# One comparison of two tensors for a group's plain one-hot, and two wider products for the block sums, in the first gather of a graph network kernel

## The chip, the cores and the metric

The kernel runs on one core of a Trainium2 chip, as one program. The metric is the device time of one execution in microseconds (us), as the median of several runs. Engines are named as the profile names them: PE (TensorE, matmul), PEld (its weight loads), DVE (VectorE), ACT (ScalarE), POOL (GpSimd) and SP.

## What is computed

The reference is a two-layer graph model on 3125 nodes with 256 features and 50000 edges, sorted by destination. Each layer adds to the nodes' rows `x` a graph network over the edges and a mixer of the normalised rows, and then a feed-forward part with experts. Cut to what the change touches, the first layer is:

```
xn = layernorm(x)
x  = x + gnn0(xn, src, dst, edge_weight) + mixer0(xn)    # the stage that is changed
x  = x + ffn0(layernorm(x))                              # two experts for all nodes
xn = layernorm(x)
x  = x + gnn1(xn, edge_index) + mixer1(xn)               # the second gather
x  = x + ffn1(x)                                         # 2 of 16 experts per node
```

`gnn0` sums for every node the rows `xn[src]` of its edges, weighted by `edge_weight`, and puts the sum through small linear maps. `gnn1` needs, beside its own sum, how many edges each node has. `mixer0` has a linear map to 768 channels, a batch norm, a second block-diagonal map, then for each of 8 heads of 32 channels and each node `vk = v k^T`, `out = vk q`, divided by `v`. With a sequence length of one that is `v * (sum over the head's channels of k*q-like products)`, so it needs sums over blocks of 32 channels.

## The kernel before

The nodes are 25 tiles of 128. The edges are 98 groups of 512, each held as 4 columns of 128 edges. Groups run from the last to the first, and a group's destinations lie in a window of 80 nodes. For each group of the first gather (a step of the schedule):

- POOL issues 4 indirect DMAs (`read_rows`, L414), one per column, into a ring of 4 groups. It waits for PE to be done with the group four before.
- DVE builds the plain one-hot of the group (`window0`, L1742): 4 columns x 80 places in bf16, one comparison for each column, of `iota` with that column's destination as a scalar per partition. It is done two groups ahead.
- ACT scales each column by the edges' weights (`weigh`, L877), which gives the weighted one-hot in fp32.
- PE multiplies rows by weighted one-hots (`gather_pe`, L427) and ones by plain one-hots (L431), the second for the count of edges. An fp32 product is two instructions of each kind in the trace.
- DVE adds the window's sums to the accumulator (`add_window`, L440), at a start that it reads from a table into a register (L438).

Between the groups, in an order written out by hand (lists of steps such as `SECOND`, `BLOCKS`, `TOTAL`, `DIVIDE`), PE, ACT and DVE do the mixer and the node updates of the tiles. A tile takes about 3.25 groups. On PE, `mixer_conv` (L1189), `mixer_second` (L1201), `mixer_blocks` (L1210 and L1213: sums over blocks of 32 channels, as products with a matrix `blockones`), `mixer_total` (L1219), `mixer_out` (L1224, L1225, L1228), `node_rows` (L1241, L1243) and transposes (L1258). On DVE, `mixer_products` (L1627 to L1632), `mixer_bound` (L1635), `mixer_divide` (L1641 to L1645, of which L1642 is a reciprocal of 512 columns), `node_input` (L1657), `node_output` (L1663, L1664) and, for every few tiles, the parts (L1681, L1699, L1706, L1714). On ACT, `mixer_relu` is L886.

In each step DVE does `add_window` of group g, then `window0` of group g+2, then what it has of the mixer and the nodes. PE waits ahead of step g for the addition of group g-2. After the first gather come the feed-forward part, the second gather (which builds its own one-hot in fp32 at L1920 and is not touched), and the experts.

The schedule's steps of the block sums and of the window stand in these functions:

Of the kernel before, what the change touches and what calls it, by code (L numbers as in the profile page):

```python
# [40 lines left out]
ALU = mybir.AluOpType  # L41
# [4 lines left out]
P = 128  # L46
# [11 lines left out]
C = 4  # L58
# [3 lines left out]
W = 80  # L62
MAXR = -(-N // W)
NA = NP + P
GR = G
# [47 lines left out]
RINGS = (3, 2)  # L113
# [66 lines left out]
def bass_gps_kernel(nc, A, out):  # L180

    with ExitStack() as ctx:
        def sb(name, shape, dt=F32):
            return ctx.enter_context(nc.sbuf_tensor(name, shape, dt))
# [3 lines left out]
        def S(name):  # L188

            if name not in semaphores:  # L190
                semaphores[name] = ctx.enter_context(nc.semaphore(name))
            return semaphores[name]
# [9 lines left out]
        iota = sb("iota", [P, P])  # L202
# [3 lines left out]
        blockones = sb("blockones", [P, P])  # L206
# [4 lines left out]
        def table(k):  # L211
            return tables[:, k, :].rearrange("p (g c) -> p g c", c=C)
# [3 lines left out]
        rel = table(2)  # L216
# [20 lines left out]
        PS = ctx.enter_context(nc.psum_tensor("PS", [P, 8, 512], F32))  # L237
# [5 lines left out]
        def areas(*sizes, start=0):  # L243
            at, found = start, []
            for n in sizes:
                found.append(work[:, at:at + n])
                at += n
            assert at <= NWORK, at
            return found

        def v3(ap, b):
            return ap.rearrange("p (a b) -> p a b", b=b)
# [4 lines left out]
        oh16 = oh16_.bitcast(BF16).rearrange("p (s c w) -> p s c w", s=RINGS[0], c=C)  # L257
# [3 lines left out]
        wc_, bd_, wres_, w1t_, w2t_, brow_, bres_, dw_, bn_, hh_, ks_, sq_, sqsum, oo_, osq_, rr_, ff_, y_, ust_, junk = areas(  # L261
            KD * TD, KQ * P, 4 * D, KD * D, KD * D, 2 * D, D, KQ, 6 * KQ, 20 * P, 2 * P, 2 * KQ * P, P, 4 * P, 4 * P, 8 * P, 3 * P,
            YRING * D, 2 * D, D, start=GATHER)
        wc, bd, wres, w1t, w2t = v3(wc_, TD), v3(bd_, P), v3(wres_, D), v3(w1t_, D), v3(w2t_, D)
        hh = hh_.rearrange("p (s j n) -> p s j n", s=2, j=10)
        ks, sq, oo, osq, ff = (v3(a, P) for a in (ks_, sq_, oo_, osq_, ff_))
# [251 lines left out]
        def slot(u):  # L518

            return PS[:, u % 4, 0:D]  # L520
# [592 lines left out]
        def _(pe):  # L1113
            pe.wait_ge(S("consts"), 14)
            for q, rows in enumerate((sf, rf, wrow)):
                pe.wait_ge(S("tab_rows"), q + 1)
                for j in range(C):
                    ins = nc.tensor.transpose(PS[:, q, j * P:j * P + G], rows[:, j * P:(j + 1) * P], ident[0:G, 0:G])
# [5 lines left out]
            for t in range(T):  # L1124
# [6 lines left out]
                for k in range(KD):  # L1131
                    ins = nc.tensor.transpose(PS[:, t % 2, k * P:(k + 1) * P], MB[:, t, k * P:(k + 1) * P], ident[:, :])
# [72 lines left out]
            def mixer_blocks(o):  # L1205
                pe.wait_ge(S("mix_qv"), o + 1)
                if o > 0:
                    pe.wait_ge(S("mix_o"), o)
                for j in range(2):
                    nc.tensor.matmul(PS[:, 4, j * P:(j + 1) * P], blockones[:, :], hh[:, o % 2, 4 + j, :],  # L1210
                                     start=True, stop=True)
                for j in range(2):
                    ins = nc.tensor.matmul(PS[:, 4, (2 + j) * P:(3 + j) * P], blockones[:, :], ks[:, j, :],  # L1213
                                           start=True, stop=True)
                ins.then_inc(S("mix_blk"), 1)

            def mixer_total(o, bank):
                pe.wait_ge(S("mix_sq"), o + 1)
# [42 lines left out]
            for g in range(STEPS0):  # L1261
                if 2 <= g < GR:
                    pe.wait_ge(S("added"), g - 1)
                for o in range(T):
                    if TOTAL[o] == g:
                        mixer_total(o, PS[:, 5 + g % 2, :])
                    if MIXED[o] == g:
                        mixer_out(o, PS[:, 5 + g % 2, :])
                if g < GR:
                    gather_pe(pe, 0, g)  # L1270
                for t in range(g * SCALED, min((g + 1) * SCALED, T)):
                    scaled_tile(t)
                if g == FACTORS:
                    batch_norm_products()
                if g == FACTORS + 1:
                    batch_norm_sums()
                for o in range(T):
                    if BLOCKS[o] == g:
                        mixer_blocks(o)
                    if SECOND[o] == g:  # L1280
                        mixer_second(o)
                    if CONV[o] == g:
                        mixer_conv(o)
                    if N0[o] == g:
                        node_rows(o)
                    if TURN0[o] == g:
                        turn_part_row(o)
# [4 lines left out]
            for k in range(KD):  # L1292
                ins = nc.tensor.matmul(PS[0:1, 5, 0:E0], ysum[:, k:k + 1], wr[:, k, :], start=k == 0, stop=k == KD - 1)
# [9 lines left out]
            with pe.Fori(0, NCH) as c:  # L1303
# [5 lines left out]
                for u in range(U):  # L1309
                    pe.wait_ge(S("f0_dfree"), slot_free(c * U + u, u))  # L1310
                    for e in range(TOPK):
                        for k in range(4):
                            ins = nc.tensor.matmul(slot(u), f0h[:, e, k, u * P:(u + 1) * P], f0w2[:, e, k, :],  # L1313
                                                   start=(e, k) == (0, 0), stop=(e, k) == (TOPK - 1, 3))
# [25 lines left out]
            for c in range(-(-T // 4)):  # L1340
                if c >= 2:
                    pe.wait_ge(S("dinv_row"), c - 1)
                n = min(4 * P, NP - c * 4 * P)
                nc.tensor.matmul(PS[:, 3 + c % 2, 0:n], ones[:, :], mflat[:, c * 4 * P:c * 4 * P + n],
                                 start=True, stop=True).then_inc(S("dinv_mm"), 1)
# [88 lines left out]
            for c in range(TOPK * NI):  # L1434
                pe.wait_ge(S("f1_high"), c + 1)
                pe.wait_ge(S("f1_both"), c + 1)
                for u in range(U):
                    ins = nc.tensor.matmul(PS[:, 7, 0:2 * NTILE], lows[:, c % 2, u, :],
                                           both[:, c % 2, u, :, :].rearrange("p a n -> p (a n)"),
                                           start=(c, u) == (0, 0), stop=(c, u) == (TOPK * NI - 1, U - 1))  # L1440
# [51 lines left out]
        def _(v):  # L1492
# [6 lines left out]
            for t in range(1, T):  # L1499
                if FIRST[t - 1] < FIRST[t]:  # L1500
                    ins = nc.vector.memset(need[:, FIRST[t - 1]:FIRST[t]], float(t * P - 1))
# [61 lines left out]
            n2, n, lo, hi, ln, fac = (sc[:, k, :] for k in range(6))  # L1563
# [174 lines left out]
                ch(nc.vector.tensor_reduce(out=ysums[:, :, p], in_=XNT[:, :, (T - hi) * P:(T - lo) * P], axis=AX.X, op=ALU.add))  # L1738

            def window0(g):  # L1740
                for j in range(C):
                    ins = nc.vector.tensor_scalar(oh16[:, g % RINGS[0], j, :], iota[:, 0:W], rel[:, GR - 1 - g, j:j + 1], None,  # L1742
                                                  ALU.is_equal)
                ins.then_inc(S("oh16"), 1)

            nc.vector.memset(hb[:, :, D:D + 1], 1.0)
            window0(0)
            window0(1)
            for t in range(SCALED):
                scaled_row(t)  # L1750
            for g in range(STEPS0):
# [9 lines left out]
                if g + 2 < GR:  # L1761
                    window0(g + 2)
# [69 lines left out]
            for e in range(TOPK):  # L1832
                ins = nc.vector.tensor_scalar(f0w2[:, e, :, :], f0w2[:, e, :, :], wexp[:, e:e + 1], None, ALU.mult)
# [199 lines left out]
            for t in range(T):  # L2033
                ins = nc.vector.max(out=top[:, t, :], in_=lg[:, t, :])
            ch(ins)
            for t in range(T):
                ins = nc.vector.max_index(out=topi[:, t, :], in_max=top[:, t, :], in_values=lg[:, t, :])
# [18 lines left out]
            for e in range(E1):  # L2056
                ins = nc.vector.tensor_tensor_scan(out=lg[:, :, e], data0=ones[:, 0:T], data1=cnt[:, :, e],
                                                   initial=0.0, op0=ALU.mult, op1=ALU.add)
# [35 lines left out]
            for c in range(TOPK * NI):  # L2094
                k, at = c // NI, c % NI * U
# [145 lines left out]
```

## Time and profile before

| | us |
|---|---|
| median of 3 runs | 1777.71 |
| lowest, highest | 1771.54, 1782.69 |
| the profiled execution, time | 1775.96 |
| the profiled execution, span | 1774.2 |
| its mean granted clock of TensorE | 0.889 of full |

The span is what the trace covers; the execution's own time is 1.8 us more. The first gather's steps run from about 40 to 610 us of the span. Busy times are those in which an engine has an instruction in work; for PE they are modelled. "issue" is time in which an engine waited for nothing that the profile shows. The chain of waits is followed back from the end of a stretch, at each step to what released it, or to the instruction before it on its engine. In the timeline the bracket says how long the engine was idle ahead of a row, and what ended that.

### The profile page before, as it was taken

The page shows a single profiled execution, that of the slowest core. Times are in us where ns is not written, and L with a number is a line of the kernel's source. Part 1 is how long each engine was busy: PE and PEld are TensorE (multiplying, and loading weights), DVE is VectorE, ACT ScalarE, POOL GpSimd, SP SyncE. Part 2 cuts the span into 40 slices and gives each one's busy share as a digit, 9 for nine tenths or more (in the row PEclk, how much of TensorE's full clock was granted, in tenths as well). Part 3 has the DMA queues.
Part 4 walks back from the last instruction along what each step waited for, and adds up shares of the span by engine and source line. Part 5 has one row for each costly group of instructions (what it writes and reads, how often), then busy time and mean ns, then how long its engine had stood idle before and what let it go on. Part 6 is the DMA issues. An engine that isn't in the chain of part 4 may idle for free.

```text
span 1774.2 us, 28734 instructions
## 1 busy us (share of the span) xinstructions
PE 1462.5 (82%) x9858; PEld 1343.6 (76%) x9858; DVE 984.1 (55%) x2927; ACT 634.0 (36%) x1814; POOL 996.4 (56%) x970
## 2 busy tenths in 40 slices
PE   1999999989898619999589899899888449999950
PEld 1889988988788507777388899889888349999950
DVE  8338778887979751223577763323332473333337
ACT  2445564655564422454422112212111103333322
POOL 3657777767676334000377777777776334555513
PEclk9999999999999759999778779889998669999985
DMA  6323333333232110000333334434343651222243
GB/s 211 110 81 99 99 100 98 103 88 101 79 97 77 48 60 1 15 15 15 121 103 104 104 93 120 120 106 120 105 121 99 235 178 63 73 67 69 70 150 103
DMA packets 87206, 169.33 MB, mean 95 GB/s; under 512 B 20304, under 2 KB 49275, under 8 KB 87070
## 3 DMA queue, kind: packets, MB, share of 16 engines
q0 software_dynamic: 43776, 119.60, 22.8%
q1 hardware_dynamic: 42945, 47.39, 8.1%
q8 instruction: 77, 1.26, 0.3%
q10 hardware_dynamic: 348, 0.60, 0.1%
q14 instruction: 60, 0.48, 0.1%
HBM read 145.82 MB, written 21.70 MB: 94 GB/s over the span
## 4 chain that ended last, share of the span: by engine, by line
PE 63%; DVE 23%; issue 4%; ACT 4%; POOL 1%; DMA 1%; DVEq 1%; SPq 0%; POOLq 0%; ACTq 0%
PE PS L427 16%; PE PS L1458 7%; PE PS L1470 6%; PE PS L1356 5%; PE PS L570 5%; PE PS L1313 5%; PE PS L1374 5%; DVE work L1642 3%; DVE work L1742 2%; PE PS L1189 2%; PE PS L1224 1%; PE PS L1149 1%; DVE big L440 1%; POOL work L414 1%; DVEq L438 1%
## 5 line engine op out<-in xcount | busy, mean ns | idle before, releaser
L414 POOL DMA_INDIRECT work<-xs_table,tables x392 | 383.3, 978 | 300.8 <-issue 298.1
L414 POOL DMA_INDIRECT work<-xn_table,tables x392 | 399.1, 1018 | 182.5 <-issue 136.8
L427 PE MATMUL PS<-work 128*128 128x80 f32 x3136 | 427.5, 296 | 43.4 <-issue 23.1
L427 PEld LDWEIGHTS PS<-work 128*128 128x128 f32 x3136 | 414.5, 212 | 52.6 <-issue 30.0
L440 DVE TENSOR_TENSOR big<-big,PS 128x240 f32 (+1 forms) x196 | 71.0, 362 | 279.1 <-PE PS L427 179.1
L877 ACT ACTIVATE work<-work,tables 128x80 f32<-128x80 bf16 x392 | 109.1, 352 | 137.3 <-DVE work L1742 137.0
L1044 ACT ACTIVATE work<-PS,work 128x128 f32<-128x128 f32 x200 | 56.1, 373 | 225.3 <-PE PS L1356 225.1
L1089 ACT ACTIVATE work<-PS,f0r 128x128 f32<-128x128 f32 x256 | 73.0, 368 | 156.6 <-PE PS L1458 156.6
L1458 PEld LDWEIGHTS PS<-tables,work 128*128 128x128 f32 x1024 | 122.1, 196 | 2.7 <-issue 1.1
L1458 PE MATMUL PS<-tables,work 128*128 128x128 f32 x1024 | 122.4, 279 | 0.7 <-DVE work L2147 0.7
L1470 PE MATMUL PS<-work 128*128 x512 | 119.4, 379 | 0.0
L1356 PE MATMUL PS<-work 128*128 128x128 f32 x800 | 106.5, 297 | 1.7 <-DVE work L1930 1.7
L1356 PEld LDWEIGHTS PS<-work 128*128 128x128 f32 x800 | 104.1, 214 | 1.9 <-DVE work L1930 1.9
L823 POOL DMA_INDIRECT expert_rows<-tables,zeros x64 | 63.1, 986 | 72.8 <-DVE tables L2158 63.2
L1470 PEld LDWEIGHTS PS<-work 128*128 128x128 f32 x512 | 92.3, 190 | 14.2
L570 PE MATMUL PS<-big,work 128*128 x320 | 89.5, 442 | 12.6 <-ACTq L996 12.6
L817 POOL DMA_INDIRECT work<-token_rows,zeros x64 | 62.6, 978 | 61.2 <-PE PS L1448 47.6
L1374 PE MATMUL PS<-work 128*128 128x256 f32 x400 | 94.7, 382 | 1.8 <-ACT work L1044 1.8
L570 PEld LDWEIGHTS PS<-big,work 128*128 128x128 f32 x320 | 62.1, 195 | 39.1 <-issue 15.1
L1313 PE MATMUL PS<-work 128*128 128x256 f32 x400 | 87.6, 380 | 3.5 <-ACT work L579 3.5
L1313 PEld LDWEIGHTS PS<-work 128*128 128x128 f32 x400 | 75.6, 190 | 16.1 <-issue 6.0
L1642 DVE RECIPROCAL work<-work 128x512 f32<-128x512 f32 x25 | 83.8, 3354 | 0.9
(413 smaller groups left out, 2479.1 us busy)
## 6 DMA issues: line engine op xcount, KB each, us to landing
big<-in_f_w SPq DMA_DIRECT2D x1, 8192.0 KB, 25.6
work<-in_f_w SPq DMA_DIRECT2D x1, 8192.0 KB, 34.8
work<-expert_rows SPq DMA_DIRECT2D x5, 1280.0 KB, 11.6
work<-xn_table,tables POOLq DMA_INDIRECT x392
work<-xs_table,tables POOLq DMA_INDIRECT x392
xn_table<-MB SPq DMA_DIRECT2D x5, 640.0 KB, 3.3
xs_table<-MB SPq DMA_DIRECT2D x5, 640.0 KB, 3.3
token_rows<-MB SPq DMA_DIRECT2D x5, 640.0 KB, 4.1
```

Source lines behind the costliest of these rows:

```text
L414: nc.gpsimd.indirect_dma_start(out=gath[:, g % B, j, :], out_offset=None, in_=dram, in_offset=bass.IndirectOffsetOnAxis(ap=idx[:, GR - 1 - ...
L427: ins = nc.tensor.matmul(PS[:, 5 + g % 2, k * W:(k + 1) * W], gath[:, g % B, j, k * P:(k + 1) * P], oh[:, g % RINGS[layer], j, :], start=j ...
L440: nc.vector.tensor_tensor(into, into, v3(PS[:, 5 + g % 2, 0:planes * W], W), ALU.add).then_inc(S("added"), 1)
L570: ins = nc.tensor.matmul(PS[:, 4 + n % 4, 0:HALF], w[k], rhs(k, c * CH + h * HALF), start=k == 0, stop=k == KD - 1)
L877: ins = nc.scalar.activation(oh[:, g % RINGS[0], j, :], oh16[:, g % RINGS[0], j, :], ACT.Copy, scale=ewt[:, GR - 1 - g, j:j + 1])
L1089: ins = nc.scalar.activation(ht[:, n % 2, m, :], PS[:, 2 + n % 2, m * P:(m + 1) * P], ACT.Relu, bias=b1s[:, n % 2, m:m + 1])
L1313: ins = nc.tensor.matmul(slot(u), f0h[:, e, k, u * P:(u + 1) * P], f0w2[:, e, k, :], start=(e, k) == (0, 0), stop=(e, k) == (TOPK - 1, 3))
L1356: ins = nc.tensor.matmul(up_slot(m), g1w1[:, k, m * P:(m + 1) * P], agg[:, o % 3, k, :], start=k == 0, stop=k == KD - 1)
L1374: ins = nc.tensor.matmul(down_slot(event), g1h[:, o % 2, m, :], g1w2[:, m, :], start=m == 0, stop=m == 7)
L1458: ins = nc.tensor.matmul(PS[:, 2 + n % 2, m * P:(m + 1) * P], w1s[:, n % 2, j, m * P:(m + 1) * P], xt[:, n % 2, j, :], start=j == 0, stop= ...
L1470: ins = nc.tensor.matmul(PS[:, 6 + n % 2, 0:D], ht[:, n % 2, m, :], e_w2[:, ds(e, 1), m, :].rearrange("p a f -> p (a f)"), start=False, st ...
L1642: ch(nc.vector.reciprocal(r, r))
```

## The change

The plain one-hot of a group is made by one comparison of two tensors with 320 columns. Its inputs are `iota`'s 80 places, repeated for each of the 4 columns of edges, and the 4 destinations, each repeated 80 times, both as access patterns with a step of zero. Before, it was four comparisons of 80 columns. The block sums take two adjacent blocks of `hh`, and the two of `ks`, as one moving operand of 256 columns each, in place of four products of 128. Results, buffers, semaphores, their counts and the places in the order are the same.

```
             def mixer_blocks(o):
                 pe.wait_ge(S("mix_qv"), o + 1)
                 if o > 0:
                     pe.wait_ge(S("mix_o"), o)
-                for j in range(2):
-                    nc.tensor.matmul(PS[:, 4, j * P:(j + 1) * P], blockones[:, :], hh[:, o % 2, 4 + j, :],
-                                     start=True, stop=True)
-                for j in range(2):
-                    ins = nc.tensor.matmul(PS[:, 4, (2 + j) * P:(3 + j) * P], blockones[:, :], ks[:, j, :],
-                                           start=True, stop=True)
-                ins.then_inc(S("mix_blk"), 1)
+                nc.tensor.matmul(PS[:, 4, 0:2 * P], blockones[:, :], hh[:, o % 2, 4:6, :].rearrange("p j n -> p (j n)"),
+                                 start=True, stop=True)
+                nc.tensor.matmul(PS[:, 4, 2 * P:4 * P], blockones[:, :], ks_, start=True, stop=True)\
+                    .then_inc(S("mix_blk"), 1)
...
             def window0(g):
-                for j in range(C):
-                    ins = nc.vector.tensor_scalar(oh16[:, g % RINGS[0], j, :], iota[:, 0:W], rel[:, GR - 1 - g, j:j + 1], None,
-                                                  ALU.is_equal)
-                ins.then_inc(S("oh16"), 1)
+                places = iota[:, 0:W].rearrange("p (c w) -> p c w", c=1).to_broadcast((P, C, W))
+                at = rel[:, GR - 1 - g, :].rearrange("p (c w) -> p c w", w=1).to_broadcast((P, C, W))
+                nc.vector.tensor_tensor(oh16[:, g % RINGS[0], :, :], places, at, ALU.is_equal).then_inc(S("oh16"), 1)
```

## Rows read from the trace of the kernel before

**Rows 1.** The page: span, then busy us, share and instructions of each engine.
```profile
span 1774.2 us, 28734 instructions
PE 1462.5 (82%) x9858; PEld 1343.6 (76%) x9858; DVE 984.1 (55%) x2927; ACT 634.0 (36%) x1814; POOL 996.4 (56%) x970
```

**Rows 2.** Busy time by stretch: stretch, its length, then as the first row says.
```profile
core 0: us, PE busy (x) PEld busy (x) DVE busy (x) ACT busy (x) POOL busy (x), PEclk, DMA share, GB/s
50.00:110.00 60.00, 57.43 (x402) 50.08 (x403) 20.46 (x70) 23.79 (x75) 39.77 (x42) 1.00 0.32 93
...
110.00:240.00 130.00, 126.67 (x1055) 122.41 (x1055) 94.26 (x241) 70.56 (x208) 96.16 (x94) 0.97 0.33 96
240.00:605.00 365.00, 325.14 (x2566) 310.95 (x2566) 306.85 (x780) 203.44 (x626) 255.23 (x249) 0.95 0.31 91
```

**Rows 3.** Chain of waits of 240 to 605 us, by line.
```profile
by line: DVE work L1642 12.9%; PE PS L427 10.6%; DVE work L1742 7.1%; PE PS L1224 4.8%; issue 4.2%; PE PS L1189 4.1%; DVE big L440 3.7%; DVE work L1644 2.7%; PE PS L1228 2.5%; DVE work L1629 2.4%; DVE work L1641 2.4%; DVE X L1706 2.2%; DVEq
```

**Rows 4.** The same of 110 to 240 us.
```profile
by line: PE PS L427 29.2%; PE PS L1189 11.3%; DVE work L1642 7.8%; PE PS L1201 6.3%; PE PS L1224 5.3%; DVE work L1742 3.9%; PE PS L1241 2.9%; issue 2.8%; PE PS L1228 2.7%; PE PS L1243 2.7%; PE PS L1176 2.4%; PE PS L431 2.3%; DVE big L440 2.
```

**Rows 5.** Waits in 240 to 605 us: us in total, times, longest.
```profile
PE PS L1219 <- DVE work L1632: 15.9, 8, 3.7
PE PS L1258 <- DVE work L1664: 5.8, 4, 2.2
POOL work L414 <- PE PS L431: 30.0, 15, 4.7
```

**Rows 6.** Timeline of DVE and PE, one step: start, us, engine, line.
```profile
361.87 1.91 PE L427 MATMUL PS<-work 128*128 128x80 f32 x16
...
367.26 0.78 DVE L1742 TENSOR_SCALAR work<-iota,tables 128x80 bf16<-128x80 f32 x4
367.96 0.41 DVE L1627 TENSOR_TENSOR work<-work 128x256 f32<-128x256 f32 x1
368.30 0.42 DVE L1628 TENSOR_TENSOR work<-work 128x256 f32<-128x256 f32 x1
368.63 0.95 DVE L1629 TENSOR_TENSOR work<-work 128x768 f32<-128x768 f32 x1
...
370.98 0.46 PE L1219 MATMUL PS<-work,ones 128*128 128x128 f32 x2 [3.66 <-DVE work L1632]
371.27 3.22 PE L427 MATMUL PS<-work 128*128 128x80 f32 x16
```

**Rows 7.** Lines 2099 and 1742: ns min/median/max, first and last start, forms.
```profile
L2099 DVE TENSOR_TENSOR work<-iota,sc x10: 484/493/802, 1426.3 to 1448.7; 128x320 f32<-128x320 f32 x10
L1742 DVE TENSOR_SCALAR work<-iota,tables x392: 241/256/477, 45.2 to 600.5; 128x80 bf16<-128x80 f32 x196
```

**Rows 8.** Chain of waits on PE at full clock: start, us, line, instructions.
```profile
310.39 0.86 PE PS L1243 x4
...
313.15 0.52 PE PS L1210 x4
313.67 0.45 PE PS L1213 x4
```

**Rows 9.** Timeline of POOL and DVE, two places: a held gather, an unheld one.
```profile
150.26 1.97 POOL L414 DMA_INDIRECT work<-xn_table,tables  x1 [0.30 <-issue]
150.46 0.95 DVE L1629 TENSOR_TENSOR work<-work 128x768 f32<-128x768 f32 x1
...
240.26 0.82 DVE L1742 TENSOR_SCALAR work<-iota,tables 128x80 bf16<-128x80 f32 x4
240.34 0.95 POOL L414 DMA_INDIRECT work<-xn_table,tables  x1 [0.30 <-issue]
```

**Rows 10.** Line 414 in all of the first gather; then POOL's waits, 110 to 240.
```profile
L414 POOL DMA_INDIRECT work<-xn_table,tables x392: 940/946/2357, 39.6 to 594.9; - x196
...
POOL work L414 <- PE PS L431: 6.1, 3, 4.9
```

**Rows 11.** Timeline, group 34: its last gather, and PE's product of its rows.
```profile
233.80 1.23 POOL L414 DMA_INDIRECT work<-xn_table,tables  x1 [0.30 <-issue]
236.93 1.98 PE L427 MATMUL PS<-work 128*128 128x80 f32 x16
```

**Rows 12.** Who waited longest for the old comparisons, over the whole span.
```profile
ACT work L877 <- DVE work L1742: 137.0, 62, 8.9
```

## The prediction

> **What bounds the kernel now.** I read the page first. PE is busy for 82% of the span and DVE for 55% [rows 1], but these are means over stages that have different limits, and the change touches the first gather alone. So I cut that stage in two by stretch [rows 2]. From 110 to 240 us PE is busy for 126.67 of 130 us. From 240 to 605 us it is busy for 325.14 of 365, so it idles for 39.9 us, and DVE is busy for 306.85. That is 84%, without the register reads and gaps between its instructions, which do not count as busy. The chain of waits shows which of the two leads: in the late stretch its longest pieces are DVE's reciprocal with 12.9%, PE's gather products with 10.6% and then the comparisons of line 1742 with 7.1% [rows 3]; in the early stretch PE's products lead and the comparisons have 3.9% [rows 4]. The waits say the same from PE's side: in the late stretch its longest are for DVE's products (15.9 us in 8 times) and for DVE's node output (5.8 us) [rows 5]. POOL is the third candidate. It waits in the late stretch for PE for 30.0 us in total [rows 5], but in the early one only for 6.1 us, in 3 waits [rows 10], and group 34's rows are there shortly before PE takes them: its last gather ends at 233.80 + 1.23 = 235.03 us and PE starts at 236.93 [rows 11]. So the early stretch has PE full and POOL almost full, and the late one goes back and forth between DVE and PE. ACT's 137.0 us of waiting for the old comparisons [rows 12] is not worth a gain by itself, since PE hardly waits for ACT.
>
> **The change, part by part.**
>
> *The comparison, on DVE.* Four old ones run 0.78 us, and the instruction behind them starts 367.96 - 367.26 = 0.70 us after the first [rows 6]. What one with 320 columns takes is shown far behind the first gather: line 2099 compares the same kind of operands, repeated in the same two ways, over 320 columns in 493 ns (median), 484 at best [rows 7]. It writes fp32 where the new one writes bf16. Behind an instruction of 256 columns the next one starts after 0.33 us (368.30 to 368.63) though it lasts 0.42 [rows 6], so 0.09 us of a duration overlaps the next one. The new comparison then takes 0.49 - 0.09 = 0.40 us of DVE's time from start to start. The gain is 0.70 - 0.40 = 0.30 us for a group; by ends it is 0.78 - 0.49 = 0.29. I take 0.30. The bounds are 0 (the 802 ns that line 2099 took once [rows 7]) and 0.37 (as little as the 0.33 us of 256 columns). Over 98 groups that is 29 us less on DVE.
>
> *What of it lies on the path.* In the late stretch the comparisons have 7.1% of 365 = 25.9 us of the chain, which is 25.9 / 0.78 = 33 groups' worth. At 0.30 us each the chain gets shorter by 9.9 us. More is possible only where a DVE that is ahead shortens waits beyond those groups: 249 gathers start there [rows 2], four to a group, so 62 groups, so 62 x 0.30 = 18.7 us is the ceiling. Less comes where PE takes over at once. In the early stretch the chain has 3.9% of 130 = 5.1 us, which is 6.5 groups and 2.0 us, but PE idles for only 3.3 us there and POOL has no slack, so I count 0.5 us, between 0 and 2.0. Before 110 us I count nothing: PE is busy for 57.43 of 60 us from 50 to 110, DVE for 20.46 [rows 2], so PE's work hides all of it. Without that cover the 11 groups or so there would give at most 3.3 us.
>
> *The block sums, on PE.* The four products are eight instructions, 0.52 + 0.45 = 0.97 us; two fp32 products with 256 columns are four instructions, 0.86 us on line 1243 [rows 8]. Halving the count does not halve the time, as one with 256 columns takes about what two with 128 do. The gain is 0.11 us for each of 25 tiles, 2.7 us in all. PE leads about half the time, so 1.3 us, between 0 and 2.7. DVE and ACT read the sums later than before at no place, because the second product ends earlier than the fourth did.
>
> *The granted clock.* In the late stretch it is 0.95 of full on average [rows 2]. With the levels 1.2 and 2.4 GHz, a tenth of the time, 36 us, is at the low one. An example stands in the rows: behind PE's 3.66 us of waiting for DVE the 16 gather instructions take 3.22 us, where 1.91 is usual [rows 6]. Shorter waits on DVE should take some such spells away. All of them cost at most 36 / 2 = 18 us of PE's work. Of 39.9 us of PE's idle time about 10 go, a quarter, so up to 4.5 us, of which I count 1; from -2 (spells move to worse places) to +4.5.
>
> *POOL.* A gather takes 0.946 us in the median but up to 2.357 [rows 10]. The long ones show why: one that starts at 150.26 takes 1.97 us, while DVE instructions with two inputs in SBUF run from before its start, the longest until 150.46 + 0.95 = 151.41; one that starts at 240.34, within the old comparisons (one tensor and a scalar), takes 0.95 [rows 9]. So the new comparison can hold a gather and the old did not. A gather starts every 0.95 + 0.30 = 1.25 us, and a hold wants its start inside the comparison's 0.49 us: four times in ten, by half of 0.49 on average, 0.1 us for a group. Over the 24 groups of the early stretch (94 gathers [rows 2]), where POOL has next to no slack, that is up to 2.4 us. POOL was done with group 34 for 1.9 us before PE took it, transfer included, so part of it is hidden. I take 1.0 us lost, between 0 and 2.4. In the late stretch 62 x 0.1 = 6 us goes into the 30.0 us that POOL waits. The Trainium skill, SBUF — State Buffer, section Who interferes with whom, has two rules for this: a DVE instruction with two inputs in SBUF contends with a GpSimd instruction that reads SBUF, but `tensor_tensor` was not seen to stall DMAs that GpSimd issues, while `tensor_scalar` in a two-port mode can. By the second of them the change would free POOL and this term would not be a loss; rows 9 speak for the first.
>
> **The sum:** 9.9 + 0.5 + 1.3 + 1.0 - 1.0 = 11.7 us, say 12, off the profiled execution's 1775.96 us. The median of the runs is 1.75 us above that execution, so I forecast 1777.71 - 12 = about **1765 us** as the median. About 1% is what a measurement of this kernel can tell from no change; it lies at 1760 and 1795 us.
>
> **The rivals.**
>
> *A: DVE sets the whole late stretch.* Then all 18.7 us come off, with 1.3 of PE and up to 4 from the clock: 24 us, 1754 us. For it speak DVE's busy share of 84% without its gaps and PE's longest waits, which are all for DVE [rows 2, 5]. Against it: 10.6% of the chain is still gather products alone [rows 3], so PE leads for a part.
>
> *B: PE or ACT takes each place at once.* DVE's gain goes into longer waits of DVE for PE, and only the block sums and a few us are left: 2 to 4 us, 1774 us. For it speaks that PE's idle time is 39.9 us in many small waits, each of which ends where another engine is nearly late too. A variant is that the new comparison is no shorter. By pieces of the trace the change would give nothing on DVE if it took 0.78 us, as once on line 2099 [rows 7], and the time would then be 1777.71 - 1.3 = 1776. The Trainium skill has a rule that leads there: VectorE: DVE Perf Modes, section The perf-mode tier table, gives fp32 `tensor_scalar` in SBUF two elements a cycle and `tensor_tensor` one, so that one comparison of 320 columns would stream for twice as long as the four of 80. In the trace four with 80 columns take 0.78 us and one with 320 takes 0.49 [rows 6, 7], so what each instruction costs beside its columns outweighs it.
>
> *C: POOL becomes the bound, and it gets slower.* If DVE's new comparison meets a gather's start in every group, since both follow PE, each group loses up to 0.49 us on POOL. In the early stretch 24 groups lose 12 us, which nothing hides past the 1.9 us of group 34; in the late one 62 x 0.49 = 30 us just fills POOL's 30.0 us of waiting, and DVE's gain has nowhere to go. The end would be about 12 us later: 1790 us. It decides from about 0.1 us of holding for a group in the early stretch. For it: POOL runs there nearly without a wait [rows 10]. Against: POOL runs its 1.25 us beat while the steps of DVE vary, so their places drift against each other.
>
> **How the numbers follow.** The forecast (1757 to 1772) has 55%, A (1748 to 1757) 19%, B (1772 to 1778) 16%, C 6%, and 4% is left for something that I do not see. The low ends of the five terms add up to 0 + 0 + 0 - 2 - 2.4 = -4.4 us (1782) and the high ends to 18.7 + 2.0 + 2.7 + 4.5 - 0 = 27.9 us (1750). With 2 in 10 left out the range is **1750 to 1778 us**: it drops C, the outermost parts of A and B, and the unseen. Faster by over 1% (below 1760) are A and about 12 of the forecast's 55: 31%. Slower by over 1% wants over 18 us, more than C's middle: 5%. The rest, 64%, is within 1%.
>
> **What would show it.** Line 1740 in the new trace should have 98 instructions at about 490 ns, and the next DVE instruction should start 0.40 us later. The block sums should be 4 instructions per tile and 0.86 us. ACT's waits for the comparison should fall well below 137 us. In the late stretch DVE's busy time should fall by more than 20 us and PE's idle time to about 30, and POOL's waits for PE should be shorter than 30 us. The early stretch should end within 2 us of where it did. Gathers longer than 1 us should overlap line 1740 now and then. The forecast is wrong if the new comparison takes over 0.6 us, if POOL stops waiting for PE, or if the difference comes from behind 610 us, where nothing has changed.

## The result

Over 20 runs each the changed kernel takes 1766.07 us (1760.49 to 1773.37) and the one before 1780.7 us in the median. The ratio is 0.9931, with a 95% interval of 0.9919 to 0.9943, so by the ratio 12.3 us are gone (10 to 14); the two medians lie 14.6 us apart. The forecast was 1765 us, 12 less than the first three runs' median of 1777.71, and within 1%. The profiled executions differ by 11.1 us in span (1774.2 and 1763.1).

The page of the changed kernel, span and engines, answers to [rows 1]:

```profile
span 1763.1 us, 28240 instructions
PE 1463.8 (83%) x9758; PEld 1341.7 (76%) x9758; DVE 956.1 (54%) x2633; ACT 634.0 (36%) x1814; POOL 989.9 (56%) x970
```

DVE has 294 instructions less (98 for 392) and 28.0 us less of busy time. PE has 100 less and is busy for as long as before.

Busy time by stretch, as in [rows 2]:

```profile
110.00:240.00 130.00, 127.76 (x1036) 123.46 (x1036) 88.26 (x166) 69.89 (x207) 94.66 (x95) 0.96 0.33 96
240.00:605.00 365.00, 331.16 (x2530) 313.35 (x2529) 295.57 (x609) 207.26 (x631) 251.51 (x250) 0.93 0.32 91
```

A stretch that is fixed in time holds more groups now, so it understates what changed. It is better to cut by groups. These are rows of DVE's timeline, the additions of group 34 and of group 97 (the last), first of the changed kernel and then of the one before, whose group 34 stood at 239.83 us:

```profile
241.10 0.41 DVE L440 TENSOR_TENSOR big<-big,PS 128x240 f32 x1 [0.45 <-issue]
598.74 0.40 DVE L440 TENSOR_TENSOR big<-big,PS 128x240 f32 x1 [4.11 <-PE PS L431]
```

```profile
609.30 0.41 DVE L440 TENSOR_TENSOR big<-big,PS 128x240 f32 x1 [4.40 <-PE PS L431]
```

From group 34 to 97, the late part of the first gather, it is 357.6 us where it was 369.5: 11.8 us less. Busy time of just these two stretches, before and after:

```profile
239.83:609.30 369.47, 328.84 (x2585) 314.45 (x2583) 307.02 (x781) 206.61 (x630) 255.40 (x249) 0.94 0.31 90
241.10:598.74 357.64, 326.31 (x2513) 309.86 (x2511) 289.50 (x594) 206.33 (x629) 250.72 (x249) 0.94 0.32 93
```

Of the 11.8 us, 9.3 are idle time of PE (40.6 to 31.3) and 2.5 are busy time of PE. From group 12 to 34, the early part, it is 108.7 us (132.40 to 241.10) where it was 111.0 (128.86 to 239.83): 2.3 us less. Against this, the changed kernel's profile reached group 12 late, by 3.5 us. Its first addition came 2.3 us later (60.53 for 58.19). From there to group 12 it took 71.9 us at a granted clock of 0.93, where the profile before has 70.7 us at 0.95. In the timeline of PE the transposes ahead of the gather took 12.38 us before and 14.14 us here, though the change does not touch them:

```profile
41.39 12.38 PE L1132 MATMUL PS<-ident,MB 128*128 128x128 f32 x46 [2.38 <-ACT big L868]
```

```profile
41.38 14.14 PE L1132 MATMUL PS<-ident,MB 128*128 128x128 f32 x46 [2.38 <-ACT big L868]
```

Over the profiles of the kernels below the first addition lies at 57.7 to 62.5 us, and the way from it to group 12 takes 71.9 to 76.0 us at clocks of 0.93 to 0.89, with the old comparison and with the new. That is a part of the spread of single executions. Behind the gather nothing changed: the distance was 10.6 us at group 97 and is 11.1 at the end.

The chain of waits by line, of 240 to 605 us and then of 110 to 240, answers to [rows 3, 4]:

```profile
by line: DVE work L1639 12.9%; PE PS L427 11.4%; issue 4.8%; PE PS L1221 4.3%; DVE work L1740 4.1%; PE PS L1189 3.7%; DVE big L440 3.5%; DVE work L1641 2.7%; PE PS L1225 2.5%; DVE X L1703 2.5%; DVE work L1638 2.5%; ACT work L925 2.4%; DVEq 
```

```profile
by line: POOL work L414 23.7%; PE PS L427 23.5%; PE PS L1189 9.0%; issue 8.5%; PE PS L1201 6.4%; PE PS L1176 3.9%; PE PS L1221 2.7%; DVE work L1639 2.6%; PE PS L1238 2.2%; DMA work<-xn_table,tables 2.1%; PE PS L1240 2.0%; PE PS L431 1.8%; P
```

In the late stretch the comparison's share fell from 7.1% to 4.1% and the reciprocal (now line 1639) still leads. In the early stretch POOL's gathers are in the chain with 23.7%, where they had no place among the first pieces before. That is no sign that POOL sets the pace there: its waits for PE from 110 to 240 us rose from 6.1 us to 10.7, and what a faster POOL is worth is measured below.

The new comparison's own row, by its line; then what waits for it, from the view of waits; then one of them with the next instruction in DVE's timeline:

```profile
L1740 DVE TENSOR_TENSOR work<-iota,tables x98: 484/492/566, 45.2 to 589.4; 128x320 bf16<-128x320 f32 x98
```

```profile
ACT work L877 <- DVE work L1740: 122.2, 59, 8.5
```

```profile
101.52 0.49 DVE L1740 TENSOR_TENSOR work<-iota,tables 128x320 bf16<-128x320 f32 x1
101.93 0.15 DVE L1594 TENSOR_SCALAR sc<-PS 128x2 f32<-128x2 f32 x1
```

It takes 492 ns in the median, as line 2099 did with 493 [rows 7], and the next instruction starts 0.41 us later. This term was right to 0.01 us.

### The profile page after: what moved, and what is told of

Read it like the earlier page. It is cut to its first block, busy times and chain, and to the rows that moved or that the text cites. A ratio compares the mean times of both kernels' runs of the same rounds, so it can differ in the third digit from the quotient of the medians.

```text
span 1763.1 us, 28240 instructions
## 1 busy us (share of the span) xinstructions
PE 1463.8 (83%) x9758; PEld 1341.7 (76%) x9758; DVE 956.1 (54%) x2633; ACT 634.0 (36%) x1814; POOL 989.9 (56%) x970
## 4 chain that ended last, share of the span: by engine, by line
PE 63%; DVE 21%; issue 5%; ACT 5%; POOL 3%; DMA 2%; DVEq 1%; SPq 0%; POOLq 0%; ACTq 0%
PE PS L427 15%; PE PS L1455 7%; PE PS L1467 6%; PE PS L1353 6%; PE PS L570 5%; PE PS L1310 5%; PE PS L1371 5%; DVE work L1639 3%; POOL work L414 3%; PE PS L1189 1%; PE PS L1149 1%; PE PS L1221 1%; DVE big L440 1%; DVE work L1740 1%; DVEq L438 1%
## 5 line engine op out<-in xcount | busy, mean ns | idle before, releaser
L414 POOL DMA_INDIRECT work<-xs_table,tables x392 | 383.1, 977 | 300.7 <-issue 297.0
L414 POOL DMA_INDIRECT work<-xn_table,tables x392 | 392.5, 1001 | 181.5 <-issue 136.8
L877 ACT ACTIVATE work<-work,tables 128x80 f32<-128x80 bf16 x392 | 109.1, 352 | 123.0 <-DVE work L1740 122.2
```

What stands on the lines that cost most here:

```text
L414: nc.gpsimd.indirect_dma_start(out=gath[:, g % B, j, :], out_offset=None, in_=dram, in_offset=bass.IndirectOffsetOnAxis(ap=idx[:, GR - 1 - ...
L877: ins = nc.scalar.activation(oh[:, g % RINGS[0], j, :], oh16[:, g % RINGS[0], j, :], ACT.Copy, scale=ewt[:, GR - 1 - g, j:j + 1])
```

## The experiments

The forecast's theory, called the path theory in the expectations: what DVE saves counts where DVE leads the chain, in the late part of the stage, and the block sums add about 1 us. Its rivals: the block sums carry the gain; DVE sets the whole late part; POOL holds back the early part, or is held by the comparison's two SBUF inputs. Ratios are to the kernel before on the same chip, in 5 rounds, with 95% intervals.

### Each part alone

The first kernel takes only the hunk of the diff in `window0`, the second only that in `mixer_blocks`.

> The kernel before with the new comparison alone; the block sums keep their four products. The path theory (DVE's 0.30 us per group counts where DVE leads the chain, about 33 to 37 groups of the late stretch) expects 10 to 12 us less than before, and 1 to 2 us more than the full change (ratio 0.9931). The rival that the block sums carry the gain expects less than 4 us here. The rival that DVE sets the whole late stretch expects 18 us or more.

Measured: 1767.18 us, ratio 0.9928 (0.9907 to 0.9949), 12.8 us less. That is a little over the 10 to 12 that were expected, and not above the full change but level with it.

> The kernel before with the two wider block sums alone; four comparisons per group as before. The path theory expects 1.3 us less, between 0 and 2.7 (25 tiles by 0.11 us). The rival that PE's time counts in full and saves granted clock too expects 4 us or more. If the parts act alone, the two single changes add up to the full one's 12 us.

Measured: 1778.62 us, ratio 0.9991 (0.9975 to 1.0007), 1.6 us less with zero in its interval. The two add up to the whole change within their intervals. The comparison carries it. In its profile the additions of group 34 and 97 stand so:

```profile
245.74 0.41 DVE L440 TENSOR_TENSOR big<-big,PS 128x240 f32 x1 [0.45 <-issue]
603.91 0.40 DVE L440 TENSOR_TENSOR big<-big,PS 128x240 f32 x1 [2.93 <-PE PS L431]
```

That is 358.2 us for the late part, as in the full change. With the block sums alone it is 368.1, as before. The early part is 108.9 and 111.7 us. The block sums themselves, in the chain of waits of the changed kernel (start, us, line):

```profile
310.69 0.51 PE PS L1209 x2
311.20 0.43 PE PS L1211 x2
```

They take 0.94 us where the four took 0.97 [rows 8], not 0.86: 0.03 us for this tile. Over all 25 tiles the two lines are busy for 33.3 us in the kernel before and 32.3 with the new comparison alone, and for 31.6 and 31.9 in the two with wider sums. So the wider sums save PE 0.4 to 1.7 us in all, not 2.7.

### More and less of DVE

Without comparisons:

```
             def window0(g):
+                if g >= RINGS[0]:
+                    nc.vector.sem_inc(S("oh16"), 1)
+                    return
...
```

> The changed kernel, but only the first three groups' plain one-hots are compared; later groups reuse them, with the semaphore counted up, so the counts of edges and the weighted sums are not the reference's. It takes another 0.40 to 0.49 us per group off DVE, 39 to 48 us of its work. The path theory expects a smaller return than the first 0.30 us had, since POOL's beat bounds the early stretch and PE leads more of the late one: 6 to 12 us less than the changed kernel. If DVE still set the late stretch it would be 25 us less; if PE had taken over already, under 3 us.

Measured: 1757.91 us, ratio 0.9864 (0.9846 to 0.9882), so about 12 us less than the changed kernel. The late part is 351.5 us, 6 less, and the early one 107.8. It is at the upper end of what was expected. A further 39 us off DVE returned some 12 us in the time, as the first 29 us did. The two parts of the first gather hold 7 of them in the profile, but this is the profile of the slowest of the kernel's five executions (1760.88 us), so the two figures do not describe the same run.

A second comparison, and then a sum of 320 columns with one SBUF input (478 ns in the median, for the comparison's 492); both write to a place that nobody reads, whose definition is left out here:

```
...
+                if g >= 2:
+                    nc.vector.tensor_tensor(spare[:, :, :], places, at, ALU.is_equal)
...
```
```
...
+                if g >= 2:
+                    nc.vector.tensor_reduce(out=spare[:, :], in_=ewt[:, 0:C * W // 4, :], axis=AX.XY, op=ALU.add)
```

> The changed kernel with a second, equal comparison behind the first one for 96 of the 98 groups, written to a spare place that nobody reads: 0.40 us more of DVE per group, 39 us in all, with two inputs in SBUF, which hold POOL's gathers. The path theory has DVE back above its load in the kernel before (0.80 us per group against 0.70), so it expects the gain undone: 14 to 20 us more than the changed kernel, ratio to before 1.000 to 1.005. The POOL rival (holds of gathers decide) expects several us more than the kernel with the one-input addition of the same length.

Measured: 1780.28 us, ratio 0.9991 (0.9973 to 1.0010), 10.7 us more than the changed kernel by the ratios.

> The changed kernel with a sum over 320 columns of a table that never changes behind the comparison for 96 groups, its result read by nobody: about as long on DVE as a second comparison, but with one input in SBUF, so that it should hold no gather. The path theory expects the same as with the second comparison, within 3 us, 14 to 20 us more than the changed kernel. The POOL rival expects it clearly less slow, 0 to 8 us more than the changed kernel.

Measured: 1781.7 us, ratio 1.0001 (0.9984 to 1.0019), 12.5 us more. Both undo the gain, but with 11 and 13 us and not the 14 to 20 that were expected; 39 us of DVE's time cost about 0.3 of themselves. In the profiles the late part is 368.9 and 375.2 us. The first profile is of one of its kernel's faster executions (1776.23 us) and the second of one of the slower (1784.97), so the difference need not be one of the two kernels. The POOL rival wanted the second kernel clearly faster than the first. It is not. Groups of POOL's gathers by line, of the two-input kernel and of the one-input kernel (count, busy us and mean ns, idle):

```profile
L414 POOL DMA_INDIRECT work<-xn_table,tables x392 | 394.3, 1006 | 196.4 <-issue 135.8 <-PE PS L431 60.6
```

```profile
L415 POOL DMA_INDIRECT work<-xn_table,tables x392 | 392.7, 1002 | 196.5 <-issue 135.9 <-PE PS L432 60.5
```

The kernel with the second comparison has gathers 4 ns longer in the mean, 1.6 us in all, and POOL waits for PE for 60 us in both. Holds by the comparison do exist. In the changed kernel's timeline one gather starts within it and takes 1.22 us where 0.95 is usual:

```profile
132.84 0.49 DVE L1740 TENSOR_TENSOR work<-iota,tables 128x320 bf16<-128x320 f32 x1
132.93 1.22 POOL L414 DMA_INDIRECT work<-xn_table,tables  x1 [0.30 <-issue]
```

Counted over the timelines of the whole first gather, 49 gathers start within a new comparison and 24 of them last over 1 us, 4.0 us over the usual in total. Before, 58 started within an old one and 4 were long, 2.9 us in total. The gathers that start within the first three lines of `mixer_products` or in the two-input steps around the reciprocal were long 52 times before, by 22.9 us in total, and 39 times in the changed kernel, by 13.7 us. So the gathers as a whole got shorter, from 1018 ns in the mean to 1001, though the comparison itself holds a little more than it did.

### A faster POOL

POOL gathers three of four columns in the first gather. The number of landed rows that PE waits for is lowered to match, in lines left out here, and of the product's line only the part that differs is shown:

```
...
-                for j in range(C):
+                for j in range(C if layer else C - 1):
...
-  gath[:, g % B, j, k * P:(k + 1) * P],
+  gath[:, g % B, j if layer else min(j, C - 2), k * P:(k + 1) * P],
```

> The kernel before, but POOL gathers three of the four columns' rows of each group in the first gather, and the fourth column's product takes the third's rows, so the first layer's sums are not the reference's. POOL's beat falls from 5.0 to 3.75 us per group; PE and DVE do the same work. If POOL's beat holds up the early stretch before the change already, it is 3 to 6 us faster than before. If PE alone sets that stretch (126.67 of 130 us busy), it is the same within 3 us.

Measured: 1777.31 us, ratio 0.9976 (0.9962 to 0.9991), 4.3 us less than before.

> The changed kernel with the same three of four gathers. If POOL held back a part of the change's gain in the early stretch, the distance to the kernel before with three gathers is larger than 12 us, by 2 to 5 us. If POOL held nothing back, the distance is 12 us again, and all of it lies in the late stretch.

Measured: 1766.66 us, ratio 0.9926 (0.9906 to 0.9946). The distance to the other is 0.0050, 9 us, not 14 to 17; the 12 that were expected if POOL held nothing back are within the intervals. Against the changed kernel with four gathers it is 1 us, within the intervals too. So POOL held back next to nothing of the gain. In the profiles the early part is 109.0 us with the old comparisons and 107.3 with the new one, which is 1.7 us apart, where four gathers had 2.3. PE is busy for 106.2 of the 107.3 us, so its own work is what stands there. Where the 4.3 us of the first kernel come from is open: its profile is 2.0 us shorter in the early part and 5.8 in the late one (363.7 us), where POOL waits for PE anyway. With 357.8 us in the second kernel, the late part's gain is 5.9 us in this pair, half of what four gathers show.

### The same in the second gather

The same form, with `places` and `at` as in the first gather:

```
...
-                for j in range(C):
-                    ins = nc.vector.tensor_scalar(oh[:, g % 2, j, :], iota[:, 0:W], rel[:, GR - 1 - g, j:j + 1], None, ALU.is_equal)
-                ins.then_inc(S("oh"), 1)
+                nc.vector.tensor_tensor(oh[:, g % 2, :, :], places, at, ALU.is_equal).then_inc(S("oh"), 1)
...
```

> The changed kernel, and the second gather's one-hot made by one comparison of 320 columns too, with fp32 output. PE waits for these comparisons for 13.5 us in 11 waits in the second gather, and DVE is busy for 70% of its first 200 us. The path theory expects 3 to 6 us less than the changed kernel, as the one comparison ends 0.29 us earlier, and more groups than the 11 gain from a DVE with less of a queue; the rival that POOL is held by the new comparison in the second gather, where PE waits for rows too, expects 0 to 5 us more.

Measured: 1769.64 us, ratio 0.9948 (0.9930 to 0.9965), 3 us above the changed kernel rather than 3 to 6 below, though the intervals of the two overlap. The expected gain is not there, and 3 us more lies in what the POOL rival expected (0 to 5). In the second gather PE waits longer for the comparison, not less; first the changed kernel, then this one, from 860 to 1400 us:

```profile
PE PS L427 <- DVE work L1916: 13.5, 11, 3.2
```

```profile
PE PS L427 <- DVE work L1917: 18.3, 11, 2.4
```

POOL is busy with the second gather's indirect DMAs for 385.6 us where it was 383.1 in the changed kernel, and from the addition of group 97 to the end it is 1167.3 us where it was 1164.4. Over all other profiles that distance is 1159.5 to 1165.0. All this agrees with the POOL rival, but 2.5 us of POOL's time and one profile do not show it. Why a comparison that ends 0.29 us earlier is waited for longer was not settled. In the first gather, which is the changed kernel's, this profile has a late part of 361.0 us, so 3 us can lie between two executions of the same work.

### Where the next bound lies

The changed kernel was run once more as a yardstick for this chip:

> The changed kernel itself, as a yardstick on the chip of the two that follow. Ratio to before 0.991 to 0.995; the late stretch (from group 34's addition to group 97's) takes 357 to 361 us where the kernel before took 369.

Measured: 1765.2 us, ratio 0.9920 (0.9902 to 0.9939); the late part is 357.2 us.

```
                 ch(nc.vector.tensor_tensor(r, at[:, 6:10, :], ff[:, 2:3, :].to_broadcast((P, 4, P)), ALU.add))
-                ch(nc.vector.reciprocal(r, r))
```

> The changed kernel without the mixer's reciprocal of 512 columns (25 of 3.35 us), so that the mixer's output is not the reference's. It takes 84 us off DVE in single pieces of 3.35 us, which lead the chain of the late stretch with 12.9%. The path theory expects that PE's waits in the late stretch, 34 us in all, mostly go, and 20 to 30 us less than the changed kernel, with PE busy for over 97% of what is left. If the waits came from elsewhere (ACT, the granted clock), it would be under 12 us.

Measured: 1740.89 us, ratio 0.9784 (0.9770 to 0.9799), 24 us below the yardstick, in the middle of what was expected. The late part is 332.9 us. PE does not come to 97% though. Busy time of 240 to 580 us, and the chain of that stretch:

```profile
240.00:580.00 340.00, 319.24 (x2554) 304.74 (x2552) 231.28 (x588) 211.47 (x640) 255.37 (x252) 0.97 0.35 99
```

```profile
by line: PE PS L427 26.3%; PE PS L1189 11.2%; POOL work L414 11.0%; PE PS L1221 7.6%; issue 7.1%; PE PS L1201 6.1%; PE PS L1238 4.2%; PE PS L1225 3.9%; PE PS L1240 3.6%; DMA work<-xn_table,tables 2.4%; PE PS L431 2.1%; PE PS L1209 2.1%; PE 
```

PE is busy for 94%, its own products lead the chain, and POOL's gathers are in it with 11.0% and their DMAs with 2.4%. With 84 us less on DVE, POOL is the next after PE by this chain; no run took work off POOL here.

### When the comparison is made

The same comparison, first behind the mixer's and the node's work of its step, then at the step's very start. The first move:

```
                 add_window(v, 0, g)
-                if g + 2 < GR:
+                if g + 2 < GR and g <= FACTORS + 2:
                     window0(g + 2)
...
                         mixer_products(o)
+                if g + 2 < GR and g > FACTORS + 2:
+                    window0(g + 2)
```

> The changed kernel, but from step 10 on DVE makes the comparison for group g+2 behind the mixer's and the node's work of step g, not ahead of it. DVE's work is the same. PE waits for DVE's mixer products for 14.0 us in 5 waits in the late stretch, and the comparison stands ahead of them. The path theory expects each of these waits to be 0.4 us shorter and, as PE hardly waits for the one-hot, 2 to 4 us less than the changed kernel. The rival (only DVE's total counts) expects the same time; if the one-hot now comes late for ACT and PE, it is several us more.

Measured: 1808.96 us, ratio 1.0179 (1.0157 to 1.0202): 46 us slower than the changed kernel on this chip, where 2 to 4 us less were expected, and far more than the "several us" of the case that the one-hot comes late. The timeline of one step shows why:

```profile
298.48 0.41 DVE L440 TENSOR_TENSOR big<-big,PS 128x240 f32 x1 [0.38 <-issue]
...
299.98 3.35 DVE L1639 RECIPROCAL work<-work 128x512 f32<-128x512 f32 x1
...
304.70 0.48 DVE L1740 TENSOR_TENSOR work<-iota,tables 128x320 bf16<-128x320 f32 x1
...
305.22 1.12 ACT L877 ACTIVATE work<-work,tables 128x80 f32<-128x80 bf16 x4 [6.69 <-DVE work L1740]
...
306.24 2.18 ACT L886 ACTIVATE work<-PS,work 128x128 f32<-128x128 f32 x6
306.44 3.67 PE L427 MATMUL PS<-work 128*128 128x80 f32 x16 [3.33 <-DVE big L440]
```

The comparison now stands behind the reciprocal. ACT waits 6.69 us for it, with the mixer's relu (L886) queued behind on the same engine. PE too gets its work late and waits 3.33 us. The bracket names DVE's addition, which ended at 305.51, but PE needs the weighted one-hot too, and ACT finished that at 305.22 + 1.12 = 306.34, 0.1 us ahead of PE's start. PE then runs its gather in 3.67 us where 1.91 is usual; the granted clock of 306 to 311 us is 0.52. From group 34 to 97 this kernel takes 399.5 us, ACT waits for the comparison for 178.1 us in 46 waits, PE is idle for 59.3 us where it was 31.3, and it is busy for 340.2 us where it was 326.3, at a clock of 0.90 for 0.94. The expectation had looked at whether PE waits for the one-hot, and not at what else is behind ACT's wait for it.

The opposite move:

```
             for g in range(STEPS0):
+                if g + 2 < GR:
+                    window0(g + 2)
                 for o in range(T):
                     if TOTAL[o] == g:
...
                 add_window(v, 0, g)
-                if g + 2 < GR:
-                    window0(g + 2)
```

> The changed kernel, but DVE makes the comparison for group g+2 at the very start of step g, ahead of its waits for PE's sums of group g, not behind the addition. Its total work is the same. In the late stretch of the changed kernel DVE waits for PE's sums for some 34 us in 18 waits; a comparison of 0.40 us put into each takes up to 7 us off DVE's path there, and ACT, which with the comparison put later stood in front of it for 6.7 us at a time and held its other work back, has its one-hot earlier. The path theory expects 2 to 8 us less than the changed kernel. The rival that DVE's total alone counts expects the same within 2 us. If the addition that PE waits for comes later by the comparison wherever DVE is behind, it is 1 to 5 us more.

Measured: **1750.12 us**, ratio 0.9840 (0.9812 to 0.9868), 16 us below the changed kernel by its ratio of 0.9931 (11 to 21 by the two intervals, as the changed kernel was not run beside it) and 28 us below the one before. It is the fastest of those that leave no work out, and twice as good as the upper end of what was expected. The additions of group 34 and 97, and ACT's wait for the comparison from 240 to 605 us; the last row is the changed kernel's own:

```profile
242.54 0.41 DVE L440 TENSOR_TENSOR big<-big,PS 128x240 f32 x1 [0.44 <-issue]
590.29 0.40 DVE L440 TENSOR_TENSOR big<-big,PS 128x240 f32 x1 [3.21 <-PE PS L431]
```

```profile
ACT work L877 <- DVE work L1740: 49.1, 18, 7.5
```

```profile
ACT work L877 <- DVE work L1740: 82.7, 37, 8.3
```

The late part is 347.8 us, 9.9 less than in the changed kernel, though DVE's work is the same. ACT's waits for the comparison fall by 33.6 us and from 37 to 18. DVE's waits for PE's sums did not fall: from group 34 to 97 they are 29.3 us in 18 waits in place of 27.9 in 16. So the 7 us that were counted from filling those waits are not what the trace shows. Two other things changed: DVE's idle time ahead of its additions for which the profile shows no releaser (`issue`) fell from 14.1 us in 35 places to 8.8 in 25, and of the 9.9 us, 4.2 are idle time of PE (31.3 to 27.1) and 5.6 are busy time of PE, at a clock of 0.95 for 0.94. The two moves together point to ACT, which works on earlier, but this is argued and not shown: how much of the 16 us goes by ACT was not measured apart.

## Why the forecast held, step by step

- **The comparison's length.** Forecast 0.40 us from start to start, measured 0.41; DVE's busy time fell by 28.0 us, forecast 29. The Trainium skill, VectorE: DVE Perf Modes, section The perf-mode tier table, gives fp32 `tensor_scalar` in SBUF the 2x mode and `tensor_tensor` 1x; by streaming alone, an estimate from that table, the change would have been useless. The trace has 0.49 us for one comparison of 320 columns and 0.78 for four of 80, so what an instruction costs beside its columns decided, as forecast.
- **What lies on the path.** 9.9 us forecast in the late part, 11.8 measured in the profiles. The late part takes 357.2 to 358.2 us in three profiles with the new comparison and 361.0 in a fourth (both gathers), and 368.1 and 369.5 without it, so 7 to 12; with three gathers the pair is 5.9 apart. The share of the chain was a good measure: 7.1% fell to 4.1%, and 3.0% of 365 us is 11 us. Rival A, all 18.7 us of DVE's saving and 24 in the time, is out, and so is B with 2 to 4. The runs with more and less of DVE put numbers to it: of 29 us taken off DVE 12 count, of 39 us added 11 to 13 do.
- **The early part.** Forecast 0.5 us less 1.0 for POOL; measured 2.3 us less, outside the 2.0 that was the bound. This term was mis-sized. POOL's lack of slack did not cap it: with three gathers of four the early part gains 1.7 us. How 2.3 us come off a stretch in which PE idled for 3.3 is seen in part: PE's idle time fell by 1.1 us and its busy time by 1.2.
- **The block sums.** Forecast 1.3 us from 0.11 us for a tile, 2.7 us of PE in all. This term was mis-sized: the tile shown gains 0.03 us, and all 25 gain 0.4 to 1.7 us of PE. The 0.86 us had been read on another line (1243), which follows its sister line 1241 as the second of two. The second product of the block sums fits it (0.43 us), but the first takes 0.51, as the first two of the four had taken 0.52.
- **The granted clock.** Forecast 1 us. It is open. The mean clock of the span is 0.887 in place of 0.889, and that of group 34 to 97 is 0.94 in both. But PE's busy time there is 2.5 us shorter in the pair shown, and 323.2 to 329.5 us over the four profiles with the new comparison where the two without it have 328.8 and 334.1. So some of the late part's gain may be shorter spells at the low clock; the profiles spread too widely to say how much.
- **POOL.** Forecast 1.0 us lost. Comparisons do hold gathers (the pair at 132.84 us), but for 4.0 us in all 98 groups, 0.04 us for a group and not 0.1, and other holds fell by more, so that the gathers' mean fell from 1018 to 1001 ns. The kernels with additional work of one and of two inputs are the same within their intervals. So the sign of the term was wrong: no loss is seen. The Trainium skill, SBUF — State Buffer, section Who interferes with whom, says that a DVE instruction with two SBUF inputs contends with a GpSimd instruction that reads SBUF; the 1.22 us gather agrees. That it costs time in this kernel no run here shows. Rival C is out.
- **What was to be seen.** Right: the new line's length, POOL's waits for PE in the late stretch (24.7 us, from 30.0), the early stretch's end (group 34 is 1.3 us later after a start 2.3 later). Wrong: ACT's waits for the comparison did not fall well below 137 us (122.2), PE's idle time in the late stretch is 33.8 us and not 30, and DVE's busy time there fell by 11.3 us and not by more than 20. In part this is because the fixed stretch now holds later work: taken by groups, PE's idle time fell by 9.3 us, as the forecast's 10, and DVE's busy time by 17.5. The 20 was wrong in itself, as the forecast's own sum allowed at most 18.7 there.

Of the sum, then, 9.9 became 11.8 in the profiles, 0.5 became 2.3, 1.3 became a part of 0.4 to 1.7 us that the time does not resolve, the clock's 1.0 is open and may be inside the others, and -1.0 became none. The late part's and the early part's figures add up to 14.1 us, of which the profile shows 11.1 at its end, as it reached group 12 late. The main term was right in its mechanism and near in its size. That the whole agrees to within 1 us is luck in part: the small terms missed on both sides.

## What to carry to other kernels

Several short instructions of one engine that could be one are worth merging by what each costs beside its columns, and what that is worth is the merged line's share of the chain in the stretch where it stands, not the engine's busy time: here 12 of 29 us. Then look at where in the step the merged work stands. An operation that another engine's queue waits for in order is worth trying earlier, before its own engine can get stuck, since what is queued behind that wait comes late too: the same comparison was worth 16 us earlier and cost 46 us later. And a price read on a like instruction at one place wants a second place beside it: here the one reading promised 0.11 us for a tile, and the tile shown gained 0.03.

## What the runs showed of the hardware

- A comparison with its two inputs repeated by steps of zero (320 columns) takes 492 ns with bf16 output, as with fp32 (493).
- DVE's instructions with two SBUF inputs can hold gathers that start within them (1.22 us for 0.95): 24 of 49 that start within the new comparison lasted over 1 us, and 4 of 58 within the old ones. Twice as many such comparisons raised the mean gather only from 1001 to 1006 ns.
- The start of the first gather varies between 57.7 and 62.5 us over profiles, with PE's transposes ahead of it between 12.38 and 14.14 us in the two shown.
